# A two-layer transformer on one core: expert results added in the scan's first block, the rate chain moved, row scatters re-ordered, 64-row operands made 128

## Chip, cores and metric

The kernel runs on one core of one Trainium2 chip. The metric is device time in microseconds for one launch. Three runs of the kernel before gave 1234.3, 1237.77 and 1240.06 us; their median is 1237.77 us.

## What is computed

The input x is 8 sequences of 512 tokens of 128 float32 features (4096 tokens). Six sub-layers follow each other, each on the layer-normed x, and each is added back:

```python
x = x + 0.5 * top1_of_8_experts(norm(x))      # phase a0, hidden 256, gelu
x = x + linear_attention(norm(x))             # phase attention
x = x + 0.5 * top1_of_8_experts(norm(x))      # phase a1
x = x + 0.5 * (shared(norm(x)) + top2_of_8_experts(norm(x)))   # phase b0, hidden 512, silu
x = x + selective_scan(norm(x))               # phase mamba: gelu gate, 4-tap convolution, scan in chunks of 128 here
x = x + 0.5 * (shared(norm(x)) + top2_of_8_experts(norm(x)))   # phase b1, the weights of b0
```

Linear attention takes q = softmax over a head's 8 features, k = softmax over tokens, state = k'v for each head, out = q times state, a layer norm of out and a projection. The scan computes dt = softplus of a projection, rates = -dt*exp(A_log), their running sums and exponentials (the decays), a convolution of 384 channels with 4 taps, a parametric relu, and then for each head the chunk product and the carried state of 64 rows.

## The kernel before, in words

`X` (128 partitions x 32 tiles x 128) holds x for the whole launch, tile t and partition p being token 128t + p. Each phase is one or more blocks in which every engine has an instruction stream of its own, ordered by semaphores; a block ends when all engines are done. Batches (sequences) are four tiles of 128 tokens.

**Phases b0 and b1 (`moe`, with `shared`).** VectorE routes. GpSimd then scatters the 64 (choice, tile) pairs of rows to the sorted array `sorted_b` in HBM by indirect DMAs (`scatter`, L1098), 16 in flight. The work on sorted rows runs in NB = 71 blocks of 128 rows: SyncE loads block j (`rows_in`, needs scatter j + 7 landed, `AHEAD`), TensorE turns it (L654), multiplies up (L661, 8 passes) and down (L670, 8 passes), ScalarE activates and copies `y`, VectorE copies columns (L930), the block's weights (L924) and the destination numbers (`goes_to`, L933), and GpSimd scatters `y` back to `token_y` in HBM (`send_back`, L1104). `goes_to` of block j waits until the send-back of block j - 8 has landed, since there are eight buffers (`GROUP`). VectorE takes its instructions in order, so the column copy of the block behind waits too. On TensorE the shared expert (L607, L616) comes first. The order on GpSimd's queue is written out: scatters 0 to 24, and from then on send-back n - 24 (`LAG`) behind scatter n, up to scatter 63; then the rest of the send-backs. After that, SyncE loads the two results of each batch (`got`, L1067, 16 loads of 256 KB, rows of 512 bytes), GpSimd adds the first (L1134), VectorE the second (L1004), and in b0 VectorE takes the four statistics of the batch (L1010); in b1 SyncE sends each batch to the output (L1060).

**Mamba, first block.** VectorE normalises the statistics of all 32 tiles (`row_norm`, L193 to L207), then normalises each batch into `xw` (L215), up to two batches ahead. TensorE turns it (L1497), ScalarE copies it to `xT` (L1527), VectorE copies that to `xT_all` (L1561), TensorE computes dt (L1503) and the gate (L1508), and ScalarE applies gelu (L1532). The loop over batches is `stages`, with a hardware loop in its middle. When all batches are done, the rate chain runs alone (L1537 to L1593): three table loads on ScalarE, some fifteen small VectorE operations, two matmuls.

**Mamba, second block.** Stage j convolves batch j on TensorE (L1647, 36 passes) and scans batch j - 1: `spread` (L1671), `combine` (L1679 state, L1683 chunk product, L1687 carried state), `turn` (L1656), `pairs` (L1663). B and C have 64 rows each: `pairs` and the carried state read operands of 64 partitions, and the state's stationary operand `bs` is 64 columns wide. GpSimd makes the masked rates (`mask`, L1851) and the relu's sum (`leak`, L1864).

**Attention.** One stage holds the front of batch j and the back of batch j - 1. VectorE prepares, sums and scales q: bias (L1368), head maximum (L1369), subtraction (L1370), then after ScalarE's exponential the head sum (L1380), reciprocal (L1381) and multiplication (L1382, `q_ready`). TensorE turns q (L1219), computes the state (L1225) and the mix (L1237); ScalarE copies the mix to SBUF (L1305), VectorE takes its statistics (L1374).

The order of scatters and send-backs before:

```python
for n in range(W):
    scatter(n)
    if shared and n >= LAG:
        send_back(n - LAG)
```

Of the kernel before, what the change touches and what calls it, by code (L numbers as in the profile page):

```python
# [23 lines left out]
F32 = mybir.dt.float32  # L24
# [7 lines left out]
P = 128  # L32
# [15 lines left out]
PADS = 6  # L48
# [11 lines left out]
LAG = 24  # L60
# [3 lines left out]
BEHIND = 5  # L64
FIRST, LATER, EARLY = 2, 4, 6
# [29 lines left out]
def program(nc, x, consts, ints, vecs, rows, wqkvo, a_wg, a_w1, a_w2, b_wg, b_w1, b_w2, b_sw1, b_sw2,  # L95
            m_in1, m_dt, m_in2, m_in3, m_conv, out):
    ctx = ExitStack()
    with ctx:
# [366 lines left out]
        def moe(name, F, choices, func, wg, w1, w2, shared, final):  # L465
# [43 lines left out]
            if shared:  # L509
                tagged, rows_tagged, used_by_pool, sent = s2("tagged"), s("rows_tagged"), s("used_by_pool"), s("sent")  # L510
                result_loaded = [s(f"result_loaded{k}") for k in range(SLOTS)]
# [6 lines left out]
            with scope:  # L518
# [29 lines left out]
                got = [t(f"got{k}", [P, BT, D]) for k in range(SLOTS if shared else 0)]  # L548
# [35 lines left out]
                with nc.Block(no_gpsimd_drain=True) as block:  # L584
# [194 lines left out]
                    def _(v):  # L779
# [214 lines left out]
                        v.wait_ge(sh_added, BATCHES)  # L994

                        @turns(v, choices * BATCHES // SLOTS)
                        def _(i):
                            for k in range(SLOTS):
# [9 lines left out]
                                if k % choices == choices - 1 and not final:  # L1008
                                    for t_ in range(BT):
                                        v.bn_stats(one(stats, BT * b + t_), one(X, BT * b + t_))  # L1010

                    @block.sync
                    def _(sp):
# [42 lines left out]
                        if not shared:  # L1056
                            return
# [5 lines left out]
                        for n in range(choices * BATCHES):  # L1063
                            if n >= SLOTS:
# [3 lines left out]
                                         .rearrange("(t p) d -> p t d", p=P)).then_inc(result_loaded[n % SLOTS], 16)  # L1068
                        if final:
                            @turns(sp, BATCHES)  # L1070
                            def _(b):
                                sp.wait_ge(used, b + 1)
                                send(b)
                            sp.wait_ge(sent, 16 * BATCHES)

                    @block.gpsimd
                    def _(pool):
# [46 lines left out]
                        for j in range(W - LAG, NB):  # L1124
                            send_back(j)
# [11 lines left out]
        def attention():  # L1137
# [16 lines left out]
            with scope:  # L1154
# [8 lines left out]
                kbias, ksum, krec = ([t(f"{n}{p}", [P, 1]) for p in range(2)] for n in ("kbias", "ksum", "krec"))  # L1163
                kmax, head, means = t("kmax", [P, 1]), t("head", [P, BT * HEADS]), t("means", [P, D])
# [24 lines left out]
                with nc.Block(no_gpsimd_drain=True) as block:  # L1189
# [5 lines left out]
                    def _(pe):  # L1195
                        def stage(front, back):
# [18 lines left out]
                            if back:  # L1215
                                pe.wait_ge(q_ready, b + 1)
# [51 lines left out]
                    def _(act):  # L1268
# [14 lines left out]
                        def stage(front, back):  # L1283
# [19 lines left out]
                            if back:  # L1303
                                act.wait_ge(mixed, b + 1)
# [746 lines left out]
```

## Time and profile before

| | |
|---|---|
| the profiled execution | 1244.79 us, its span 1242.9 us |
| median of three runs | 1237.77 us |
| TensorE busy in the span | 904.5 us (73%) |
| VectorE, GpSimd, ScalarE busy | 672.3, 557.6, 495.6 us |
| mean granted TensorE clock | 0.872 of 2.4 GHz |
| b0, from the first scatter to the last send-back | 474.3 to 675.3 us |
| first loads of results in b0 to the first scan matmul | 676.7 to 746.9 us |
| scan | 746.9 to 944 us |
| b1, blocks of sorted rows | 1060.7 to 1215 us |

Times in the trace are microseconds from the span's start. PE is TensorE's matmuls, PEld its weight loads, DVE VectorE, ACT ScalarE, POOL GpSimd, SP SyncE. In a row of the timeline stand the start, the duration of the merged piece, the engine, the line, the output and inputs, how many instructions were merged, and in brackets how long the engine had been idle before it and what ended that.

### The profile page before, as it was taken

To read this page: it belongs to the slowest core of one execution; us is meant where nothing else is said; L and a number is where in the kernel's file an instruction comes from. 1 tells how busy PE (TensorE), PEld (TensorE's weight loads), DVE (VectorE), ACT (ScalarE), POOL (GpSimd) and SP (SyncE) were. 2 spreads that over 40 slices of the span, in tenths; PEclk is the share of its full clock that TensorE was granted. 3 is DMA by queue.
4 is the path that set the end of the run, shared out by engine and by line. 5 is a ranking of instruction groups with operands and counts; after the bars stand their busy time and mean duration, and the time that the engine had idled before them with its cause. 6 is when DMAs were issued, how large, how long until landed. Compare 5 with 4: busy or idle time off the path is not lost. (4 is left out here: it accounts for less than half of the span.)

```text
span 1242.9 us, 21964 instructions
## 1 busy us (share of the span) xinstructions
PE 904.5 (73%) x5928; PEld 756.7 (61%) x5929; DVE 672.3 (54%) x2383; ACT 495.6 (40%) x996; POOL 557.6 (45%) x561
## 2 busy tenths in 40 slices
PE   4028957755018869998896367999986799988891
PEld 3016745645007656897796356767765767987891
DVE  6773378874763464143343731877776660343443
ACT  4004535645004555353343144445432754443450
POOL 1017661100036725377764304767650025577754
PEclk9558978978558989999998587999986999999996
DMA  5944510000005502132222300000001002222227
GB/s 182 391 178 107 143 42 1 1 1 1 0 19 129 136 20 55 31 87 78 77 83 83 87 0 1 2 1 0 1 1 68 1 16 57 66 79 77 81 60 211
DMA packets 85322, 82.47 MB, mean 66 GB/s; under 512 B 12960, under 2 KB 76192, under 8 KB 83968
## 3 DMA queue, kind: packets, MB, share of 16 engines
q1 hardware_dynamic: 71936, 52.68, 15.4%
q0 software_dynamic: 13312, 28.91, 7.2%
q8 instruction: 33, 0.54, 0.2%
q14 instruction: 41, 0.34, 0.1%
HBM read 42.30 MB, written 39.25 MB: 66 GB/s over the span
## 5 line engine op out<-in xcount | busy, mean ns | idle before, releaser
L1104 POOL DMA_INDIRECT token_y<-b_y,b_goes_to x142 | 138.2, 973 | 98.8 <-ACT b_y L752 67.7
L661 PE MATMUL bank<-b_bxT,b_bw 128*128 128x128 f32 x1136 | 154.9, 280 | 24.5 <-DVE b_bxT L930 24.3
L661 PEld LDWEIGHTS bank<-b_bxT,b_bw 128*128 128x128 f32 x1136 | 137.8, 192 | 34.0 <-DVE b_bxT L930 33.7
L670 PE MATMUL bank<-w2B,b_hT 128*128 x1136 | 150.5, 276 | 0.0
L1098 POOL DMA_INDIRECT sorted_b<-xn,b_pos x128 | 126.3, 986 | 38.8 <-issue 36.5
L670 PEld LDWEIGHTS bank<-w2B,b_hT 128*128 128x128 f32 x1136 | 138.0, 192 | 0.7 <-issue 0.2
L745 ACT ACTIVATE b_hT<-bank 128x512 f32<-128x512 f32 x142 | 84.9, 598 | 113.6 <-PE bank L661 112.7
L930 DVE COPY b_bxT<-bank 128x128 f32<-128x128 f32 x142 | 40.9, 288 | 139.5 <-PE bank L654 139.4
L1098 POOL DMA_INDIRECT sorted_a<-xn,a_pos x32 | 31.0, 968 | 133.0 <-DVE a_pos L877 123.6
L752 ACT ACTIVATE b_y<-bank,b_gate_in 128x128 f32<-128x128 f32 x142 | 52.2, 368 | 58.7 <-PE bank L670 56.7
L924 DVE COPY b_bw<-w1B 128x512 f32 x142 | 62.6, 444 | 16.4 <-issue 12.2
L933 DVE TENSOR_TENSOR b_goes_to<-b_rows_in,b_spare 128x1 int32<-128x1 int32 x142 | 22.6, 159 | 85.5 <-DMA token_y<-b_y,b_goes_to 85.4
L745 ACT ACTIVATE a_hT<-bank 128x256 f32<-128x256 f32 x78 | 30.0, 384 | 90.7 <-PE bank L661 87.9
L616 PEld LDWEIGHTS bank<-sw2B,b_sh 128*128 128x128 f32 x512 | 59.4, 192 | 10.8 <-issue 10.8
L616 PE MATMUL bank<-sw2B,b_sh 128*128 128x128 f32 x512 | 60.0, 276 | 3.1 <-ACT xnT L722 1.6
L1098 POOL DMA_INDIRECT sorted_a<-xn,pos_a x32 | 31.4, 983 | 64.4 <-DVE pos_a L877 54.9
L930 DVE COPY a_bxT<-bank 128x128 f32<-128x128 f32 x78 | 22.7, 292 | 68.8 <-PE bank L654 63.6
L607 PE MATMUL bank<-xnT,sw1B 128*128 128x512 f32 x128 | 57.9, 595 | 1.4 <-ACT b_sh L718 0.5
L337 PE MATMUL bank<-table,xn 128*128 128x128 f32 x128 | 24.9, 329 | 44.7 <-ACT xn L328 44.7
L670 PE MATMUL bank<-w2A,a_hT 128*128 x312 | 53.1, 295 | 4.4 <-issue 3.2
L661 PE MATMUL bank<-a_bxT,a_bw 128*128 128x128 f32 x312 | 54.9, 303 | 1.6 <-DVE a_bxT L930 1.3
L596 PE MATMUL bank<-a_count,same_expert 128*128 128x3 bf16 x30 | 5.6, 186 | 67.1 <-DVE a_hits L813 67.1
(481 smaller groups left out, 2136.9 us busy)
## 6 DMA issues: line engine op xcount, KB each, us to landing
b_rows_in<-sorted_b SPq DMA_DIRECT2D x142, 65.0 KB, 1.9
b_got<-token_y SPq DMA_DIRECT2D x32, 256.0 KB, 5.4
a_rows_in<-sorted_a SPq DMA_DIRECT2D x78, 64.5 KB, 2.1
slot_y<-a_y SPq DMA_DIRECT2D x78, 64.0 KB
sorted_b<-xnT SPq DMA_DIRECT2D x4, 1170.0 KB, 19.6
w1B<-in_b_w SPq DMA_DIRECT2D x2, 2048.0 KB, 15.3
sorted_a<-xnT POOLq DMA_DIRECT2D x4, 645.0 KB, 16.3
slot_y<-xnT SPq DMA_DIRECT2D x3, 832.0 KB, 15.6
```

What stands on the lines that cost most here:

```text
L337: last = pe.transpose(bank[self.turn_banks[j % 2]][:, k * P:(k + 1) * P], xn[:, BT * j + k, 0:D], ident)
L607: pe.matmul(bank[SH_BANK[c]][:], sw1B[:, c * P:(c + 1) * P], xnT[:, b * SEQ:(b + 1) * SEQ], start=True, stop=True) \
L616: last = pe.matmul(bank[7][:, k * P:(k + 1) * P], sh[b % 2][:, c, k * P:(k + 1) * P], sw2B[:, c, :], start=(c == 0), stop=(c == NC - 1))
L661: last = pe.matmul(bank[2 + q][:, c * P:(c + 1) * P], bw1[k % DEEP][:, c * P:(c + 1) * P], bxT[q][:], start=True, stop=True)
L670: last = pe.matmul(bank[6 + q][:, 0:D], hT[q][:, c * P:(c + 1) * P], w2[:, bass.ds(e, 1), c, :], start=(c == 0), stop=(c == NC - 1))
L745: act.activation(hT[q][:], bank[2 + q][:, 0:F], func).then_inc(activated[q], 1)
L752: act.activation(y[k][:], bank[6 + q][:, 0:D], ACT.Copy, scale=gate_in[k][:]).then_inc(y_copied[q], 1)
L924: v.tensor_copy(bw1[k % DEEP][:].unsqueeze(1), w1[:, bass.ds(e, 1), :])
L930: v.tensor_copy(bxT[q][:], bank[q][:, 0:P]).then_inc(xT_copied[q], 1)
L933: v.tensor_tensor(goes_to[k][:], rows_in[k][:, D:D + 1].bitcast(I32), one(spare, GROUP * i + k), ALU.max)
L1098: pool.indirect_dma_start(sorted_x, bass.IndirectOffsetOnAxis(ap=pos[k][:, tile:tile + 1], axis=0), xn[:, tile, 0:ROW if shared else ROW_A ...
L1104: pool.indirect_dma_start(token_y, bass.IndirectOffsetOnAxis(ap=goes_to[j % GROUP][:], axis=0), y[j % GROUP][:], None) \
```

## The change

It does these things:

1. **Row scatters.** `LAG` goes; with `shared`, GpSimd issues 36 scatters first (`LEAD`), then for every five send-backs three scatters, until 64 are out.
2. **Results of b0.** The loads, both additions and the statistics leave b0's block. They stand in mamba's first block: SyncE loads four batches ahead (`LOADS`), GpSimd adds the first result, VectorE the second and takes statistics, in groups of 1, 2, 2 and 3 batches, each with a `row_norm` of its own. VectorE normalises two tiles of each batch and ScalarE the other two, ScalarE behind the gelu of the batch before. ScalarE writes the turned columns straight to `xT_all`. The hardware loop becomes straight code (`steps`).
3. **Layout of `token_y`** (b0 and b1). The ids are permuted so that a partition reads its four rows as one run of 2 KB.
4. **Rate chain.** It moves to the second block, on VectorE ahead of the stages; its two matmuls stand in stage 0 behind the third convolution, its exponentials on ScalarE there too. In stage 0 GpSimd's masks come behind `leak` and wait for the rates.
5. **Full operands.** `cT`, `carry`, `bs` and `bcT` are used with 128 partitions or columns; the lower half of `cT` is zero.
6. **Attention.** q is turned as soon as it is exponentiated. The reciprocal is kept (`qrec`), and VectorE multiplies the mix by it as it reads it from PSUM; ScalarE's copy of the mix and the multiplication of q go.

```diff
-LAG = 24
+LEAD = 36
+LOADS = 4
...
-                        for n in range(W):
+                        for n in range(LEAD if shared else W):
                             scatter(n)
-                            if shared and n >= LAG:
-                                send_back(n - LAG)
+                        if shared:
+                            scattered = LEAD
+                            for j in range(NB):
+                                send_back(j)
+                                while scattered < min(W, LEAD + 3 * (j + 1) // 5):
+                                    scatter(scattered)
+                                    scattered += 1
...
-                                pe.wait_ge(q_ready, b + 1)
+                                pe.wait_ge(q_exped, b + 1)
...
-                            if back:
-                                act.wait_ge(mixed, b + 1)
-                                act.activation(sequence(mix, b), tiles(bank[7][:]), ACT.Copy).then_inc(kept, 1)
...
+                                v.wait_ge(mixed, b + 1)
+                                wait(v, q_ready, b + 1)
+                                v.tensor_tensor(heads(sequence(mix, b)), bank[7][:].rearrange("p (h d) -> p h d", d=HD), by_head(qrec[r][:]), ALU.mult) \
+                                    .then_inc(kept, 1)
...
-                                front_own(v.reciprocal(head[:], head[:]))
-                                v.tensor_tensor(heads(qx[p][:]), heads(qx[p][:]), by_head(head[:]), ALU.mult).then_inc(q_ready, 1)
+                                v.reciprocal(qrec[p][:], head[:]).then_inc(q_ready, 1)
...
+                        for b in range(BATCHES):
+                            wait(sp, results_added, b - LOADS + 1)
+                            for c in range(2):
+                                sp.dma_start(got[b % LOADS][c][:], token_y[c * TOKENS + b * SEQ:c * TOKENS + (b + 1) * SEQ, :]
+                                             .rearrange("(p t) d -> p t d", p=P)).then_inc(results_loaded[b % LOADS], 16)
...
+                            pool.tensor_tensor(part, part, got[b % LOADS][0][:], ALU.add).then_inc(first_added, 1)
...
                             if back:
                                 b, r = back
                                 act.wait_ge(u_done, b + 1)
...
+                            if front and ahead_of(front):
+                                norm(j + 1)
...
+                                v.tensor_tensor(part, part, got[b % LOADS][1][:], ALU.add).then_inc(results_added, 1)
...
+                            row_norm(v, own, stats[:, part, :], rstd[:, part], shift[:, part], D, inner_scope, f"mamba_in{g}", scaled)
...
+                                        if not scan:
+                                            sum_rates()
+                                        spread(j, 0)
...
-                                    pe.matmul(bank[5][0:STATE, 0:INNER], bs[r][:, c, :], xdec[:], start=True, stop=True).then_inc(state_done, 1)
+                                    pe.matmul(bank[5][:, 0:INNER], bs[r][:, c, :], xdec[:], start=True, stop=True).then_inc(state_done, 1)
...
-                    carry = [tt(f"carry{k}", [STATE, INNER]) for k in range(2)]
+                    carry = [tt(f"carry{k}", [P, INNER]) for k in range(2)]
...
-                    cT = [tt(f"cT{p}", [STATE, SEQ]) for p in range(2)]
+                    cT = [tt(f"cT{p}", [P, SEQ]) for p in range(2)]
...
+                        for p in range(2):
+                            v.memset(cT[p][STATE:], 0.0).then_inc(pads, 1)
...
+def places():
+
+    tile = np.arange(2 * TILES)[None, :]
+    return SEQ * (tile // BT) + BT * np.arange(P)[:, None] + tile % BT
```

## Rows read from the trace of the kernel before

**Rows 1.** Busy time by stretch: scan and b1; x instructions; then clock, DMA share, GB/s
```profile
773.00:945.00 172.00, 162.05 (x790) 114.96 (x790) 132.04 (x222) 76.77 (x127) 106.80 (x85) 0.94 0.00 1
1091.00:1170.00 79.00, 66.61 (x539) 61.78 (x539) 29.18 (x127) 30.44 (x64) 60.46 (x64) 1.00 0.27 76
```

**Rows 2.** The chain that ended last, one step in b1: start, duration, what
```profile
1167.22 2.59 DMA token_y<-b_y,b_goes_to
```

**Rows 3.** Timeline of POOL in b0, send-backs 0 and 39
```profile
524.45 0.96 POOL L1104 DMA_INDIRECT token_y<-b_y,b_goes_to  x1 [18.19 <-ACT b_y L752]
...
624.94 0.96 POOL L1104 DMA_INDIRECT token_y<-b_y,b_goes_to  x1 [0.30 <-issue]
```

**Rows 4.** Timeline of PE in b0, the up products of blocks 2 and 3
```profile
523.60 1.06 PE L661 MATMUL bank<-b_bxT,b_bw 128*128 128x128 f32 x8
...
525.50 1.06 PE L661 MATMUL bank<-b_bxT,b_bw 128*128 128x128 f32 x8
```

**Rows 5.** Timeline of attention: its start, a steady stage, its last stage
```profile
176.59 4.59 POOL L1429 TENSOR_TENSOR X<-X,xn 128x512 f32<-128x512 f32 x4
...
177.42 6.74 DVE L1382 TENSOR_TENSOR attn_qx<-attn_qx,attn_head 128x512 f32<-128x512 f32 x1
...
226.09 0.35 DVE L1362 SCALAR_TENSOR_TENSOR attn_means<-bank,attn_krec,row 128x128 f32<-128x128 f32 x1 [0.53 <-PE bank L1225]
...
247.59 0.66 PE L1219 MATMUL bank<-table,attn_qx 128*128 128x128 f32 x4 [2.75 <-DVE attn_qx L1382]
```

**Rows 6.** Timeline of VectorE from b0's first result to mamba's first normalisation
```profile
681.24 0.69 DVE L1004 TENSOR_TENSOR X<-X,b_got 128x512 f32<-128x512 f32 x1 [11.01 <-POOL X L1134]
681.97 0.87 DVE L1010 BATCH_NORM_STATS2 stats<-X 128x6 f32<-128x128 f32 x4
...
698.26 0.22 DVE L193 TENSOR_TENSOR mamba_in_diff<-stats 128x32 f32<-128x32 f32 x1 [0.36 <-PEq L584]
...
702.12 2.14 DVE L215 TENSOR_SCALAR mamba_xw<-X,rstd,shift 128x128 f32<-128x128 f32 x8
```

**Rows 7.** Timeline of mamba's first block, its end, and the second block's first matmul
```profile
723.39 0.60 PE L1497 MATMUL bank<-table,mamba_xw 128*128 128x128 f32 x4
...
724.83 1.99 PE L1508 MATMUL bank<-win,mamba_xT 128*128 128x256 f32 x8
...
726.86 1.09 ACT L1532 ACTIVATE mamba_u<-bank 128x512 f32<-128x512 f32 x2 [1.59 <-PE bank L1508]
...
733.19 1.09 ACT L1532 ACTIVATE mamba_u<-bank 128x512 f32<-128x512 f32 x2 [2.08 <-PE bank L1508]
...
743.50 0.26 ACT L1545 ACTIVATE mamba_elast<-bank 128x128 f32<-128x128 f32 x1
...
746.93 0.76 PE L1647 MATMUL bank<-mamba_inputs_high,low_w 128*128 128x512 f32 x1 [4.21 <-POOL mamba_inputs_low L1880]
```

**Rows 8.** Groups of instructions by form: normalising one tile on ScalarE, mean ns
```profile
L328 ACT ACTIVATE xn<-X,shift,rstd 128x128 f32<-128x128 f32 x104 | 42.9, 483 | 14.3 <-DVE shift L311 14.2
```

**Rows 9.** Busy time by stretch: two microseconds of attention's projection
```profile
274.00:276.00 2.00, 0.76 (x4) 0.46 (x3) 1.97 (x8) 2.00 (x6) 0.00 (x0) 0.50 0.00 0
```

**Rows 10.** Timeline of PE in the scan, matmuls of full and of half operands
```profile
838.43 1.10 PE L1683 MATMUL bank<-xn 128*128 128x64 f32 x8
839.34 0.71 PE L1671 MATMUL bank<-mamba_masked,mamba_beyond 128*128 128x512 f32 x2
...
843.35 1.10 PE L1683 MATMUL bank<-xn 128*128 128x64 f32 x8
844.38 0.70 PE L1687 MATMUL bank<-mamba_carry,mamba_cT 64*128 64x256 f32 x2
845.01 0.66 PE L1656 MATMUL bank<-table,mamba_bcT 128*128 128x128 f32 x4
```

**Rows 11.** Busy time by stretch: loads of results in b1, reload of w1B
```profile
1226.00:1230.00 4.00, 0.00 (x0) 0.00 (x0) 1.38 (x2) 0.00 (x0) 3.10 (x3) 0.50 1.16 290
...
948.00:950.00 2.00, 0.00 (x0) 0.00 (x0) 1.90 (x8) 0.00 (x0) 0.00 (x0) 0.50 1.03 442
```

More of the change, by code:

```diff
@@ L1122, in _ @@
                             return
-                        for j in range(W - LAG, NB):
-                            send_back(j)
+                        if not final:
+                            return
                         pool.wait_ge(sh_added, BATCHES)
@@ L1487, in _ @@
                         clear_last_phase(sp)
+                        for b in range(BATCHES):
[3 more added lines that the diff above has]
+                                             .rearrange("(p t) d -> p t d", p=P)).then_inc(results_loaded[b % LOADS], 16)
+                    @block.gpsimd
+                    def _(pool):
+                        for b in range(BATCHES):
+                            part = X[:, BT * b:BT * (b + 1), :]
+                            pool.wait_ge(results_loaded[b % LOADS], 32 * (b // LOADS + 1))
+                            pool.tensor_tensor(part, part, got[b % LOADS][0][:], ALU.add).then_inc(first_added, 1)
                     @block.tensor
@@ L1549, in _ @@
                         own = Chain(v, "mamba_own")
-                        row_norm(v, own, stats[:], rstd[:], shift[:], D, inner_scope, "mamba_in")
-                        def stage(front, back):
-                            if front:
-                                j, p = front
-                                wait(v, columns, j - 1)
-                                for k in range(BT):
-                                    last = normed(v, xw[p][:, k, :], BT * j + k, one(X, BT * j + k))
-                                last.then_inc(normed_rows, 1)
-                            if back:
-                                b, r = back
-                                v.wait_ge(columns_copied, b + 1)
-                                v.tensor_copy(xT_all[:, bass.ds(b * SEQ, SEQ)], xT[r][:]).then_inc(all_columns, 1)
@@ L1563, in _ @@
-                        stages(v, stage)
-                        v.wait_ge(dt_done, BATCHES)
-                        y, y1, ln, den = (a[:] for a in small)
-                        v.tensor_scalar(y, dt_bank, 20.0, None, ALU.min).then_inc(dt_clipped, 1)
-                        v.wait_ge(dt_exped, 1)
-                        v.tensor_scalar(y1, y, 1.0, None, ALU.add).then_inc(dt_plus1, 1)
-                        v.wait_ge(dt_plus1, 1)
-                        own(v.tensor_scalar(den, y1, -1.0, None, ALU.add))
@@ L1750, in stage @@
                                     else:
+                                        if not scan:
+                                            decays()
                                         decay(j, 0)
@@ L1815, in finish @@
                                 v.bn_stats(one(u_stats, tile), one(u, tile)).then_inc(u_measured, 1)
+                            if scan and isinstance(g, int) and g == 0:
+                                v.wait_ge(decays_ready, 1)
                             for n in range(BT):
@@ L1848, in mask @@
                             def mask(b, c):
+                                if not scan:
+                                    pool.wait_ge(rates_split, 1)
                                 wait(pool, seg_done, BT * b + c - 1)
@@ L1871, in stage @@
                                         take_in(*ahead_of(conv))
-                                    if n >= 2:
+                                    if n >= 2 and scan:
                                         mask(j, n - 2)
@@ L1875, in stage @@
                                         leak(n)
+                                    if n >= 2 and not scan:
+                                        mask(j, n - 2)
                         def take_in(j, p):
```

194 lines of the change are left out of this document (113 added, 81 removed).

## The prediction

> **What bounds the kernel now.** I read the windows by stage first, then the chain of waits, then the timelines of the stages that the change touches. No single engine bounds the launch; each stage has a limit of its own. In the second half of b1's blocks TensorE works at full clock but is busy only 66.6 of 79 us, and GpSimd issues 64 indirect DMAs [rows 1]; the chain of waits goes through GpSimd's queue there and ends with a landing of 2.59 us [rows 2]. In the scan TensorE is busy 162 of 172 us, VectorE 132 [rows 1]. Between b0 and the scan, VectorE and ScalarE work through chains while TensorE waits.
>
> **Row scatters (b0, b1).** Blocks 2 and 3 start 1.90 us apart on TensorE [rows 4]; that is the pace when nothing holds it. GpSimd needs from send-back 0 to send-back 39, 78 DMAs later, 100.5 us [rows 3]: about 1.275 us each once two tag copies of some 0.5 us are taken off. A pair of scatter and send-back thus costs 2.55 us against 1.90. At TensorE's pace send-back 39 would be due at 524.45 + 39 x 1.90 = 598.5; it came at 624.94, so GpSimd was 26.4 us late. The eight buffers allow some of this: block j can start when send-back j - 9 has landed and VectorE has copied on, 2.6 [rows 2] + 1.0 us after issue, against a start at 519.8 + 1.90j, which leaves 8.8 us of allowed lateness. The rest, 17.6 us, is TensorE's wait.
> Afterwards: 11 more scatters and a tag copy before send-back 0 cost 14.5 us and fit into the 18.19 us in which GpSimd waits for it [rows 3]. Then 8 DMAs per five blocks are 10.2 us against 9.5. At send-back 47 the lateness is 75 x 1.275 + 0.5 - 47 x 1.90 = 7 us, under 8.8. The last scatter is issued at 524.45 + 74 x 1.275 + 0.5 = 619.3; landing and the load behind it, 2.6 us each at most, end at 624.5, and block 56 is turned at about 625. So the wait is gone, with half a microsecond to spare: 17.5 us per phase, 35 in both. What is late next is that last scatter. Ends: 8 us per phase if stalls come back, 17.7 at best.
>
> **Full operands.** Eight passes of L1683 take 0.91 us to the next full matmul (838.43 to 839.34) and 1.03 to the first 64-row one (843.35 to 844.38); two 64-row passes of 256 columns take 0.63 us to the next full matmul, where full passes of 256 columns come every (1.99 - 0.38)/7 = 0.23 us, so 0.46 [rows 7, 10]. Entering costs 0.12, leaving 0.17. A full stage has seven excursions (three L1687, three L1679, one group of pairs), 2.0 us; eight stages, 16 us. The trace shows no scan without them: at most 16 us, at least 3 if VectorE (132 of 172 us) takes over. I take 11, nearer the upper end since TensorE was idle only 10 us. ScalarE's wider copy of `bs` (0.2 us per batch) lies beside; VectorE's operations on 128 instead of 64 partitions have the same columns.
>
> **Attention.** VectorE sets the stage. It waits 0.53 us for the state [rows 5], because q is turned late; that goes, in seven stages some 4 us with a smaller wait beside it. In the last stage TensorE waits 2.75 us for q [rows 5]; about 2.4 go. The multiplication is not saved but moved to PSUM's mix. The 6.74 us of L1382 at the start fall while GpSimd adds without a break [rows 5]; the next operation with two SBUF inputs will be held as long, so I count 0.5. Sum 6.5; ends 3 and 9.
>
> **From b0's results to the scan.** Removed: the rate chain. The last gelu ends at 734.28 and the first convolution starts 12.65 us later, of which only 3.2 follow the end of the block (743.76) [rows 7]. The pads get two memsets, say 0.4 us; 9.1 us leave. Put in: stage 0 now has masks behind `leak`, two sums on TensorE and a table load on ScalarE; the mask order delays the second mask by some 1.7 us. Net 7.4.
> The first block is the doubtful part. Before, from the first result added by VectorE (681.24) to the last gelu 53.0 us pass. After, SyncE issues a block switch later (0.7 us). VectorE then takes for group 0 one addition and four statistics (1.6 us), the norm chain (3.86 us for 32 tiles [rows 6], 3.4 for few) and 0.6; for group 1 another 3.3 + 3.4. Batch 1 is turned at about 695.5. From there ScalarE sets the pace: its share of norm j + 1 stands behind gelu j - 1, which waits for TensorE. A period is 3.4 us of TensorE (723.39 to 726.82), 1.09 of gelu, 2 x 0.48 of norm [rows 7, 8] and 0.1: 5.5 us, against 3.3 before. Six periods, 3 us for the clock at the start (TensorE is idle before, level 1.2 GHz) and the last batch end the block near 738.3; GpSimd's additions hold VectorE 1.5 more: 739.8, 5.5 us later than before. With one more stretch at 1.2 GHz this part nets 1 us. Ends: -10 and +7.
> First the row: a VectorE operation with two SBUF inputs took 6.74 us beside GpSimd's additions [rows 5]. The Trainium skill (SBUF — State Buffer, SBUF: two separate sides) says that the two engines share a port pair as an exclusive lock, so the loser is held for whole instructions. By that rule, the trace agreeing, all eight additions could fall on VectorE's chain and the block end 10 us later instead of 1.5; mostly they fall beside statistics, so I stay with 1.5.
>
> **Results of b1 (tail).** The loads ran at 290 GB/s in rows of 512 bytes; the reload of w1B in long runs at 442 [rows 11]. 4 MB take 14.5 us at the first rate, 9.5 at the second; GpSimd's eight additions (1.26 us and more) then set the pace. I take 3; ends 0 and 5. The Trainium skill (DMA: Bandwidth & Descriptors, Specifications) gives 512 bytes as enough for line rate; by that the tail would gain nothing, and the total be 3 us less.
>
> **Sum.** 35 + 11 + 6.5 + 1 + 3 = 56.5 us. The profiled execution, 1244.8 us (span 1242.9), becomes 1188.3. It lies 7 us above the median; from the median, 1237.8 - 56.5 = 1181 us. Its own range is 1170 to 1192.
>
> **Rivals.**
> (a) The scatters come too late after all: 0.5 us of margin is little, and each stall of TensorE shifts all later blocks. If only half of the wait goes, 1181 + 17 = 1198. For: a DMA every 1.275 us leaves 7 of 8.8 us used. Against: the lateness never passes the limit in the count above.
> (b) The serial first block drops TensorE's clock. In attention's projection, with TensorE idle about 2 us at a time, the granted clock fell to 0.50 [rows 9], which is 1.2 GHz. TensorE's 3.4 us of a period would near double, 2.7 to 3.4 us more; seven batches less the stretch already counted make some 19: 1200. Against: other stretches with shorter gaps kept 1.00.
> (c) VectorE takes over in the scan, drains were hidden: 3 instead of 11, 1189.
> (d) Slower: wider waits in the scan drop its clock. At 1.2 GHz TensorE's 162 us would near double, so each microsecond of matmul at that level costs about another. The loss passes the gains of 56.5 us when more than 57 us of the scan's matmuls run there; at 75 us, 1181 + 75 = 1256. Against: the clock was 0.94 there with 10 us of idle time [rows 1].
> (e) The chain is not on the path: the send-backs are hidden anyway and b keeps its time: 1216. Against: the idle time and the chain of waits.
>
> **How the numbers follow.** Forecast 0.60, (a) 0.13, (b) 0.13, (c) 0.08, (e) 0.04, (d) 0.02. The range 1165 to 1202 takes in the forecast's bounds on the fast side (scan 16, attention 9, transition 7) and (a), (b), (c). About 0.5%, 6 us, is what a measurement of this kernel tells from no change: faster 0.96, same 0.02, slower 0.02.
>
> **What would show it.** Right: VectorE's wait for landed send-backs near zero and 132 us from the first to the last send-back; gaps of 0.91 and 0.46 us where 1.03 and 0.63 stood, a scan stage of 20.5 us instead of 22; ScalarE's gelu at 5.5 us intervals in the first block and the rate chain's operations beside the first convolution; loads of results above 350 GB/s. Wrong: SyncE waiting for scatters 60 to 63, granted clock 0.5 in the first block, or VectorE ending TensorE's waits in the scan.

## The result and the profile after

The changed kernel takes 1200.8 us (median of four runs, 1198.0 to 1206.6), the kernel before 1238.9 us beside it; the ratio is 0.9704, with a 95% interval of 0.9659 to 0.9749. It is faster by 38 us. The forecast was 1181 us: 18 us of the 56.5 did not come, and 1200.8 lies above the forecast's own range (1170 to 1192) and just under the upper end of the wide one (1165 to 1202). The profiled execution took 1200.9 us, its span is 1199.1 us, 43.8 less than that of before.

Five landmarks cut the span into stretches that can be compared one by one: the first send-back of b0, its last, the first matmul of the first convolution, the first row scaled behind the scan, and the first and last send-back of b1. Times in us; the column of the forecast is the prediction's own term.

| stretch | before | after | change | forecast |
|---|---|---|---|---|
| start to first send-back of b0 | 524.5 | 516.5 | -8.0 | -6.5 |
| send-backs of b0 | 149.9 | 132.1 | -17.8 | -17.5 |
| last send-back to first convolution | 72.6 | 83.7 | +11.1 | -2.7 |
| convolution and scan | 201.7 | 192.3 | -9.4 | -9.3 |
| to the first send-back of b1 | 116.5 | 116.5 | 0 | 0 |
| send-backs of b1 | 151.5 | 133.7 | -17.8 | -17.5 |
| last send-back to the end | 26.3 | 24.4 | -1.9 | -3 |

(The forecast splits its transition into +2.7 us gained up to the convolution and 1.7 lost in stage 0, which the scan's stretch holds beside the 11 of full operands.)

**Send-backs.** Timeline of POOL in b0, the first, one in the middle, the last; then SyncE's wait:

```profile
516.49 0.96 POOL L1106 DMA_INDIRECT token_y<-b_y,b_goes_to  x1 [4.01 <-ACT b_y L755]
...
589.06 0.96 POOL L1106 DMA_INDIRECT token_y<-b_y,b_goes_to  x1 [0.30 <-issue]
...
648.61 0.96 POOL L1106 DMA_INDIRECT token_y<-b_y,b_goes_to  x1 [0.30 <-issue]
```
```profile
SPq L1026 <- DMA sorted_b<-xn,b_pos: 46.9, 27, 3.4
```

VectorE's waits for landed send-backs in the whole launch (total us, times, longest), and the weight loads of TensorE's up products in b0 and b1 (count, busy us, mean ns, then the idle time before them and what ended it), before, then after:

```profile
DVE b_goes_to L933 <- DMA token_y<-b_y,b_goes_to: 85.4, 57, 2.1
...
L661 PEld LDWEIGHTS bank<-b_bxT,b_bw 128*128 128x128 f32 x1136 | 137.8, 192 | 34.0 <-DVE b_bxT L930 33.7
```
```profile
DVE b_goes_to L936 <- DMA token_y<-b_y,b_goes_to: 4.2, 6, 1.1
...
L664 PEld LDWEIGHTS bank<-b_bxT,b_bw 128*128 128x128 f32 x1136 | 138.1, 192 | 1.0 <-DVE b_bxT L933 1.0
```

GpSimd waits 4.01 us for block 0 where it waited 18.19 [rows 3]: the eleven scatters went there. The 71 send-backs take 132.1 us, 1.89 us per block, which is TensorE's own pace [rows 4]. VectorE's wait for landed send-backs is nearly gone, and with it TensorE's wait for the columns, 34.0 us before and 1.0 after. SyncE now waits for scatters, 46.9 us in 27 times. In b0 TensorE does not feel it, as the loads run far enough ahead. In b1 it does once: at block 56, whose load comes behind the last scatter, TensorE waits 1.2 us.

**The same windows as in [rows 1]**, moved by 24 us, which is how much earlier the scan ends and b1's send-backs begin:

```profile
749.00:921.00 172.00, 154.12 (x812) 125.29 (x812) 139.45 (x226) 81.69 (x134) 112.73 (x92) 0.93 0.00 1
1067.00:1146.00 79.00, 77.81 (x696) 77.44 (x695) 37.81 (x170) 39.50 (x82) 60.61 (x63) 1.00 0.30 84
```

In b1 TensorE is busy 77.8 of 79 us where it was 66.6. In the scan it does more instructions in less busy time.

**Mamba's first block.** Timeline from the first addition to batch 3's products, and batch 7's:

```profile
655.39 1.26 POOL L1515 TENSOR_TENSOR X<-X,mamba_got 128x512 f32<-128x512 f32 x1 [5.82 <-DMA mamba_got<-token_y]
656.68 0.69 DVE L1578 TENSOR_TENSOR X<-X,mamba_got 128x512 f32<-128x512 f32 x1 [12.16 <-POOL X L1515]
...
658.91 3.91 POOL L1515 TENSOR_TENSOR X<-X,mamba_got 128x512 f32<-128x512 f32 x3 [0.42 <-DMA mamba_got<-token_y]
659.09 1.12 DVE L199 TENSOR_SCALAR mamba_in_var<-mamba_in_var 128x4 f32<-128x4 f32 x1
...
660.45 1.11 DVE L201 TENSOR_SCALAR mamba_in_seed<-mamba_in_seed 128x4 int32<-128x4 int32 x1
661.60 1.25 DVE L204 TENSOR_TENSOR mamba_in_newton<-mamba_in_seed 128x4 f32<-128x4 f32 x1
...
674.72 1.11 PE L1526 MATMUL bank<-table,xn 128*128 128x128 f32 x4 [8.03 <-ACT xn L1548]
...
677.20 3.76 PE L1537 MATMUL bank<-win,w1B 128*128 128x256 f32 x8
...
681.00 1.08 ACT L1561 ACTIVATE mamba_u<-bank 128x512 f32<-128x512 f32 x2 [3.22 <-PE bank L1537]
...
681.97 0.87 ACT L1548 ACTIVATE xn<-X,shift,rstd 128x128 f32<-128x128 f32 x2
...
682.89 1.12 PE L1526 MATMUL bank<-table,xn 128*128 128x128 f32 x4 [1.93 <-ACT xn L1548]
...
724.86 1.97 PE L1537 MATMUL bank<-win,w1B 128*128 128x256 f32 x8
```

Three things are to be seen. Three short operations of VectorE's first chain (0.16 us each elsewhere) take 1.11 to 1.25 us while GpSimd adds. TensorE ends batch 0's products at 680.96; only then gelu runs, only then ScalarE's two tiles of batch 2 are normalised, and only then batch 2 is turned: TensorE idles 1.93 us, and as long before each later turn. And its products take 3.76 us, where they took 1.99 [rows 7]: the granted clock is 0.50 there, the level of 1.2 GHz. From batch 1 on the turns come 8.2, 8.2, 6.2, 8.2, 6.9 and 6.9 us apart; below, the time from one turn to the next is called a period. The clock in the window of batch 0's products, and in that of the whole block, from the first turn to the last gelu (the clock is the third number from the end):

```profile
674.00:682.00 8.00, 6.23 (x20) 4.98 (x20) 7.42 (x30) 3.56 (x7) 1.26 (x1) 0.50 0.24 69
...
665.00:728.00 63.00, 41.62 (x160) 32.74 (x160) 26.44 (x104) 20.69 (x41) 3.79 (x3) 0.64 0.08 26
```

### The profile page after: what moved, and what is told of

Its sections match the earlier page's. It is cut to its first block and busy times, and to the rows that moved or that the text cites. A ratio compares the mean times of both kernels' runs of the same rounds, so it can differ in the third digit from the quotient of the medians.

```text
span 1199.1 us, 21911 instructions
## 1 busy us (share of the span) xinstructions
PE 880.7 (73%) x5928; PEld 760.1 (63%) x5929; DVE 682.8 (57%) x2415; ACT 499.2 (42%) x1004; POOL 555.1 (46%) x561
## 5 line engine op out<-in xcount | busy, mean ns | idle before, releaser
L664 PE MATMUL bank<-b_bxT,b_bw 128*128 128x128 f32 x1136 | 150.0, 275 | 0.6 <-DVE b_bxT L933 0.6
```

The lines of the kernel that those rows point to most:

```text
L664: last = pe.matmul(bank[2 + q][:, c * P:(c + 1) * P], bw1[k % DEEP][:, c * P:(c + 1) * P], bxT[q][:], start=True, stop=True)
```

## The experiments

All are made from the changed kernel, except where it is said. "From addition to gelu" is the time from VectorE's first addition of a result to the end of the last gelu of the first block: 53.0 us before, 71.3 after.

### ScalarE's norm in front of the gelu

```diff
+                            if front and ahead_of(front):
+                                norm(j + 1)
                             if back:
                                 b, r = back
...
                                 last.then_inc(u_ready, 1)
-                            if front and ahead_of(front):
-                                norm(j + 1)
```

> The changed kernel with ScalarE's share of norm j + 1 in front of gelu j - 1 in the first block, nothing else. Theory (the order on ScalarE made the first block slow): the transpose of batch j + 1 no longer waits for a gelu, so TensorE goes from batch to batch at 3.4 to 3.6 us once its clock is at 1.00, and the clock stays there; the last gelu then ends 15 us earlier than the changed kernel's 71.3 us after VectorE's first addition (10 to 20; the norm chain of the third group, done 35 us after that addition, and three batches of 3.4 us set the floor), and the whole is 1201 - 15 = 1186 us. Rival (VectorE's four norm chains, held by GpSimd's additions, set the block): periods stay above 5.5 us in the later batches and the gain is under 4 us, 1197 to 1201.

1179.3 us; ratio to the kernel before 0.9544 (0.9515 to 0.9574). From addition to gelu 49.5 us, 21.8 less; the whole gains 21.5. Timeline of PE, turns and products:

```profile
676.01 1.11 PE L1526 MATMUL bank<-table,xn 128*128 128x128 f32 x4 [8.04 <-ACT xn L1548]
...
678.48 3.76 PE L1537 MATMUL bank<-win,w1B 128*128 128x256 f32 x8
682.04 1.06 PE L1526 MATMUL bank<-table,xn 128*128 128x128 f32 x4
...
687.94 0.60 PE L1526 MATMUL bank<-table,xn 128*128 128x128 f32 x4
...
691.00 0.60 PE L1526 MATMUL bank<-table,xn 128*128 128x128 f32 x4
...
704.16 1.97 PE L1537 MATMUL bank<-win,w1B 128*128 128x256 f32 x8
```
```profile
688.00:707.00 19.00, 18.13 (x117) 16.16 (x115) 6.16 (x30) 12.94 (x27) 0.00 (x0) 1.00 0.00 1
```

Behind batch 1 no turn has an idle time in front of it any more, the clock is 1.00 from 688 us on, and from batch 3 on the batches come 3.1 us apart. The theory holds, and its size (15 us, 10 to 20) was too small. VectorE's chains set when batch 1 is turned, 18.3 us after the first addition; they do not set the rest of the block.

### Filling TensorE's idle time, order kept

```diff
                                 last.then_inc(u_done, 1)
+                                for k in range(8):
+                                    pe.matmul(bank[6][:, 0:INNER], columns_of(b)[:, (k % BT) * P:(k % BT + 1) * P], win2[:], start=True, stop=True)
```

> The changed kernel with eight more 256-column matmuls into an unused bank after each batch's matmuls of the first block; their result is not read. The order on ScalarE stays. Theory (the idle 2 us per batch drop TensorE's clock, and that is part of the loss): the granted clock of the block is 1.00 after the first batches, the periods fall from 6.2 to 8.2 us to 5.5 to 6, and the block ends 7 us earlier: 1194 us. Rival (the clock does not follow this work, or these 16 us of matmuls stand in the way): periods of 8 us and more, the block as long or up to 10 us longer, 1201 to 1211 us.

1203.8 us, ratio 0.9741 (0.9711 to 0.9771), not to be told from the change. Each theory had a part of it: the clock was at full speed from the turn of batch 2 on, but eight matmuls take 3.62 us, more than the idle time, and every period from there on was 6.5 us; from addition to gelu 71.6. The run did not separate order from clock. Four matmuls (`range(4)`) do:

> The changed kernel with four more 256-column matmuls into an unused bank after each batch of the first block (eight took 3.62 us at full clock and stood in the way: every period was 6.5 us at clock 1.00). Four take 1.8 us, less than TensorE's wait for gelu and norm (1.09 + 0.87 us). ScalarE's order stays. Theory (order and clock each cost a part): clock 1.00 from the third batch on, periods of 5.2 to 5.5 us against 6.2 to 8.2, the last gelu 61 to 63 us after VectorE's first addition against 71.3, and 1191 us in all; what is left to the version with the norm in front (49.5 us) is then the order alone. Rival (the clock needs more than this, the fill does not hold it): level 0.5 in most batches, periods of 6.5 us and more, 1198 to 1202 us.

1192.7 us, ratio 0.9614 (0.9586 to 0.9641). Timeline of PE:

```profile
692.74 0.66 PE L1526 MATMUL bank<-table,xn 128*128 128x128 f32 x4 [0.21 <-ACT xn L1550]
...
694.04 1.97 PE L1537 MATMUL bank<-win,w1B 128*128 128x256 f32 x8
695.85 1.89 PE L1541 MATMUL bank<-win,w1B 128*128 128x256 f32 x8
697.95 0.66 PE L1526 MATMUL bank<-table,xn 128*128 128x128 f32 x4 [0.21 <-ACT xn L1550]
```

Periods of 5.2 us from batch 2 on, and 62.2 us from addition to gelu. Work that nobody reads makes the kernel 8 us faster, because the products take 1.97 us from batch 1 on instead of 3.6 to 3.8 in most. So of the 21.8 us between the change and the version with the norm in front, 9.1 are the clock (71.3 to 62.2) and 12.7 the order (62.2 to 49.5). The first of the two is known to some 2 us: in three more executions below whose first block has the order of the change, it took 69.6 to 70.9 us, and in a fourth 74.2, where the last products too ran at the low level.

### Both additions on VectorE

```diff
-                            pool.tensor_tensor(part, part, got[b % LOADS][0][:], ALU.add).then_inc(first_added, 1)
...
+                                v.wait_ge(results_loaded[b % LOADS], 32 * (b // LOADS + 1))
+                                v.tensor_tensor(part, part, got[b % LOADS][0][:], ALU.add).then_inc(first_added, 1)
                                 v.wait_ge(first_added, b + 1)
-                                v.wait_ge(results_loaded[b % LOADS], 32 * (b // LOADS + 1))
```

> The changed kernel with both additions of a batch's results on VectorE in the first block, none on GpSimd, so nothing of GpSimd holds VectorE's chains. Theory (the chains of the first two groups were held for 4.8 us in all, and everything behind them moves with them): the first transpose of batch 1 comes 13 us after VectorE's first addition instead of 18, the periods behind it stay at 6 to 8 us, and the whole gains 4 to 5 us: 1196 us. Rival (the later periods are set by ScalarE and the clock, and what is early at the start is lost in them): within 2 us of 1201. The rival that VectorE sets the whole block would make it slower, since it has eight additions of 0.69 us more: 1205.

1197.9 us, ratio 0.9679 (0.9652 to 0.9706), 3 us under the change; the two intervals overlap, so the profile decides. VectorE's first addition comes 1.6 us sooner after the last send-back, batch 1 is turned 15.2 us after that addition instead of 18.0, although VectorE now makes three more additions before it, and from addition to gelu it is 69.0 instead of 71.3. What holding VectorE costs is about 3 us here, net of the eight additions that moved.

With the norm in front as well:

> The norm in front of the gelu (that version: 1179 us) and both additions on VectorE (alone: 3 us less than the changed kernel). Theory (the lock between GpSimd and VectorE delays the first two groups, 2.8 us up to the first gelu and 1.6 at the first addition; nothing behind loses it, since TensorE is then never idle between batches): 1176 us, the first convolution 57 to 59 us after the last send-back against 61.6. Rival (the third group's chain of norms on VectorE becomes the bound, with eight more additions of 0.69 us in front): 1179 to 1182 us and an idle time of TensorE before the sixth batch.

1177.2 us, ratio 0.9502 (0.9479 to 0.9525). The time lies between the numbers of the two. Against the norm alone the intervals overlap, and the profile speaks for the rival: the first convolution comes 62.6 us after the last send-back, not 57 to 59 (61.6 with the norm alone). The start is quicker, then TensorE runs out of normalised batches and its clock falls. Timeline of PE:

```profile
681.59 0.60 PE L1520 MATMUL bank<-table,xn 128*128 128x128 f32 x4
...
690.04 1.12 PE L1520 MATMUL bank<-table,xn 128*128 128x128 f32 x4 [5.23 <-ACT xn L1542]
...
692.52 3.68 PE L1531 MATMUL bank<-win,w1B 128*128 128x256 f32 x8
```

### Three groups of norms; batch 0 multiplied early

Both versions have ScalarE's norm in front of the gelu as well.

```diff
-                    groups = ((0, 1), (1, 3), (3, 5), (5, 8))
+                    groups = ((0, 1), (1, 4), (4, 8))
...
-                            v.memset(cT[p][STATE:], 0.0).then_inc(pads, 1)
...
+                            pool.memset(cT[p][STATE:], 0.0).then_inc(pads, 1)
```

> The norm in front of the gelu (that version: last gelu 49.5 us after VectorE's first addition, first convolution 4.4 us behind it), with three groups of norms in the place of four, batches (0), (1 to 3), (4 to 7), and the two memsets of c on GpSimd, not on VectorE in front of the convolution. Theory (with the order mended, VectorE's chain to the last group, done 35 us after its first addition, is what holds the later batches; one chain of 3.4 us less brings the last group 3 us forward): the last gelu at 47 to 48.5 us, the convolution 3.3 us behind it, 2 to 3 us less in all, 1176.5 us. Rival (TensorE's low clock at the start and its 3.1 us per batch set the end, and the second group of three batches, 1.6 us later, delays them): the last gelu at 49.5 to 51 us, 1178 to 1180 us.

1180.2 us, ratio 0.9511 (0.9487 to 0.9534): the rival, and a little more than it said. The last gelu ends at 51.4 us, since batch 1 is turned at 20.5 instead of 18.3. The memsets on GpSimd bring the convolution to 3.7 us behind the last gelu, from 4.4. On top of that, TensorE multiplies batch 0 before it turns batch 1 (the two halves of its stage change places for j = 1):

> The version with three groups of norms, and in it TensorE multiplies batch 0 before it turns batch 1. Batch 1 was turned 20.5 us after VectorE's first addition, and TensorE had nothing to do for 10 us before that although batch 0 was ready; the low clock then made its first batches 6 us each. Theory (these 5 to 6 us leave the path, until the third group, ready 32 us after the addition, holds batch 4): the last gelu at 47 to 48.5 us instead of 51.4, and 3 us less than that version, 1176 to 1177 us. Rival (TensorE falls back to the low clock while it waits, and each batch costs 6 us again): the last gelu at 50 us or later, 1179 us or more.

1179.2 us, ratio 0.9520 (0.9492 to 0.9547), the rival again: 52.4 us. TensorE is idle between the early pieces, the low level lasts through the products of batches 0, 1 and 2 (3.6 to 3.8 us each; only 0 and 1 without the edit), and the time saved is given back. These four versions lie within the uncertainty of one another; all are faster than both kernels, and the exchange on ScalarE is the part that counts in each.

### Operands of 64 rows again

```diff
-                carry_dec = t("carry_dec", [P, INNER])
+                carry_dec = t("carry_dec", [STATE, INNER])
...
-                    bs = [tt(f"bs{p}", [P, BT, P]) for p in range(2)]
+                    bs = [tt(f"bs{p}", [P, BT, STATE]) for p in range(2)]
```

(and `cT`, `carry`, the operands of `pairs`, and the memsets, as they were before).

> The changed kernel with the scan's operands of 64 rows again (c, carry, b turned, their products), nothing else. Theory (entering and leaving a 64-row pass costs TensorE 0.12 and 0.17 us, seven excursions per stage): the gaps around them are 1.03 and 0.63 us again, the stretch from the first convolution to the first scaled row behind the scan grows by 11 us from 192.3, and the whole is 1212 us. Rival (the drains lay beside waits for VectorE and GpSimd): 3 us longer, 1204 us.

1207.1 us, ratio 0.9754 (0.9727 to 0.978). The stretch of convolution and scan is 202.7 us against 192.3, 10.4 longer. The medians are 6.3 us apart and the intervals overlap, so the stretch decides. The profiled executions are 7.7 us apart: this one came 2.8 us later to the first send-back, was 3.1 us quicker from the last one to the convolution (1.2 of it as the two memsets of `cT` are gone, so that the convolution starts 3.2 us behind the last gelu for 4.4) and 2.6 us quicker behind the scan, where the two kernels are alike. In the eleven profiles with full operands the stretch took 189.9 to 193.7 us, in the two of the kernel before 201.7, so undoing it costs 9.0 to 12.9. PE in a stage of the change, then in this kernel:

```profile
824.09 1.00 PE L1675 MATMUL bank<-xn 128*128 128x64 f32 x8
824.93 0.65 PE L1679 MATMUL bank<-mamba_carry,mamba_cT 128*128 128x256 f32 x2
825.41 0.60 PE L1648 MATMUL bank<-table,mamba_bcT 128*128 128x128 f32 x4
```
```profile
828.66 1.10 PE L1675 MATMUL bank<-xn 128*128 128x64 f32 x8
829.70 0.70 PE L1679 MATMUL bank<-mamba_carry,mamba_cT 64*128 64x256 f32 x2
830.33 0.66 PE L1648 MATMUL bank<-table,mamba_bcT 128*128 128x128 f32 x4
```

From start to start 0.84 and 0.48 us against 1.04 and 0.63: 0.20 us for going in, 0.15 for coming out. Seven such excursions would be 2.4 us per stage, some 20 us in eight stages; 10.4 show, so about half of it lay beside waits. The Trainium skill says that a change of tiling mode drains TensorE (TensorEngine Tiling (Array Packing), Key Properties); these two gaps agree with it and give its size here.

### The old order on GpSimd's queue

```diff
-                        for n in range(LEAD if shared else W):
+                        for n in range(W):
                             scatter(n)
+                            if shared and n >= LAG:
+                                send_back(n - LAG)
```

(with `LAG = 24`, and send-backs 40 to 70 behind the last scatter).

> The changed kernel with the old order on GpSimd's queue in both phases: 25 scatters, then one send-back behind each scatter. Nothing else. Theory (each pair of indirect DMAs, 2.55 us, is slower than TensorE's 1.90 us per block, and the buffers run out): from the first to the last send-back 150 us per phase again instead of 132 and 134, and 1201 + 35 = 1236 us. Rival (other parts of the change, such as the layout of the results, made the send-backs quicker): 132 to 140 us per phase, 1201 to 1215 us.

1237.1 us, ratio 0.9979 (0.9958 to 1.0): 36 us are the scatters' order, by itself. The send-backs take 149.7 and 150.5 us, for 132.1 and 133.7. Timeline of POOL in b0, first and last:

```profile
518.91 0.96 POOL L1106 DMA_INDIRECT token_y<-b_y,b_goes_to  x1 [18.25 <-ACT b_y L755]
...
668.62 0.96 POOL L1106 DMA_INDIRECT token_y<-b_y,b_goes_to  x1 [0.30 <-issue]
```

It also says what the rest of the change is worth: nothing that a measurement of the whole can show, since the first block eats it.

### The old layout of the results

```diff
-                                         .rearrange("(p t) d -> p t d", p=P)).then_inc(result_loaded[n % SLOTS], 16)
+                                         .rearrange("(t p) d -> p t d", p=P)).then_inc(result_loaded[n % SLOTS], 16)
...
-    return SEQ * (tile // BT) + BT * np.arange(P)[:, None] + tile % BT
+    return P * tile + np.arange(P)[:, None]
```

> The changed kernel with the old layout of the results (a partition reads four rows of 512 bytes, not one run of 2 KB), in both places where they are loaded. Nothing else. Theory (the loads run at 290 GB/s again): the sixteen loads of 256 KB of b1 take 14.5 us, longer than GpSimd's eight additions of 1.26 us, so from the last send-back to the end 26.3 us instead of 24.4, and the loads ahead of the first block delay VectorE's first addition by 0.5 to 1 us: 1203.5 us. Rival (GpSimd's additions set the tail either way): the tail within 0.5 us of 24.4 and the whole 1201 us.

1202.9 us, ratio 0.9712 (0.9689 to 0.9735); the whole can't tell 2 us, the stretch can: 26.4 us from the last send-back to the end against 24.4. The kernel before has 26.3 and 26.4 in its two profiles, the eleven profiles with the new layout 24.2 to 25.1, so the layout gives 1.3 to 2.2 us. Of the first block the theory was wrong: VectorE's first addition comes 8.1 us after the last send-back with either layout. GpSimd's additions and the loads of the change, and GpSimd's middle additions of this kernel:

```profile
1179.88 1.25 POOL L1141 TENSOR_TENSOR X<-X,b_got 128x512 f32<-128x512 f32 x1 [4.19 <-DMA b_got<-token_y]
...
1183.83 9.64 POOL L1141 TENSOR_TENSOR X<-X,b_got 128x512 f32<-128x512 f32 x6 [0.27 <-DMA b_got<-token_y]
```
```profile
1180.00:1188.00 8.00, 0.00 (x0) 0.00 (x0) 3.58 (x4) 0.00 (x0) 6.57 (x5) 0.50 0.97 347
```
```profile
1182.77 1.26 POOL L1141 TENSOR_TENSOR X<-X,b_got 128x512 f32<-128x512 f32 x1 [1.57 <-DMA b_got<-token_y]
...
1185.01 1.26 POOL L1141 TENSOR_TENSOR X<-X,b_got 128x512 f32<-128x512 f32 x1 [0.97 <-DMA b_got<-token_y]
```

With runs of 2 KB the loads come at 347 GB/s (284 in the same window with rows of 512 bytes), and from the third on GpSimd adds without a gap: the loads no longer set the tail, the additions do, at 1.6 us each where VectorE's fall beside them and 1.25 alone. With rows of 512 bytes GpSimd waits for each of the early loads.

### The old attention, and the kernel before once more

```diff
-                                pe.wait_ge(q_exped, b + 1)
+                                pe.wait_ge(q_ready, b + 1)
...
-                                v.reciprocal(qrec[p][:], head[:]).then_inc(q_ready, 1)
+                                front_own(v.reciprocal(head[:], head[:]))
+                                v.tensor_tensor(heads(qx[p][:]), heads(qx[p][:]), by_head(head[:]), ALU.mult).then_inc(q_ready, 1)
```

> The changed kernel with the attention phase of before (VectorE scales q before it is turned, ScalarE copies the mix), nothing else. Theory (q is ready later, so that TensorE turns it later and VectorE waits for the state, 8.0 us in all): the first send-back of b0 comes 8 us later than the changed kernel's 516.5, the rest is unmoved, 1209 us. Rival (something else ahead of b0 gave these 8 us): the first send-back where it is, 1201 us.

1199.6 us, ratio 0.9693 (0.9669 to 0.9717): no slower than the change. The first send-back is at 519.5, 3 us later, neither 8 nor 0. Hence the kernel before was profiled once more:

> The kernel before, unchanged, profiled a second time. The old attention in the changed kernel moved the first send-back of b0 by 3 us only (519.5 against 516.5), not by 8. Theory (the stages of attention gave some 2 us, and the rest of the 8.0 us between the two profiles is spread between executions in the stretches ahead, since the changed kernels had their first scatter of b0 anywhere from 463.6 to 470.1): the first send-back at 517 to 523 here, the state of the first and of the last batch of attention 61 us apart as before. Rival (the change did give 8 us there): the first send-back within 1.5 us of 524.4.

Its first send-back is at 521.4 us: 3 of the 8 us were only the profiled execution of before, which lay some 7 us over its median. The rest is spread too: in the kernels of this study whose code up to there is that of the change, the first send-back came anywhere from 513.8 to 520.2. Of the stretches in front of b0 only the one in attention follows the edit. From the state of the first batch to the sum over all mixed rows: 64.0 and 64.8 us in the two profiles of the kernel before, 65.6 with the old attention in the changed kernel, 62.0 in the change and 61.9 to 62.9 in the ten others that have its attention. Timeline of DVE in the change:

```profile
185.88 0.29 DVE L1369 TENSOR_TENSOR attn_state<-attn_means,table 128x128 f32<-128x128 f32 x1
...
230.86 0.35 DVE L1367 SCALAR_TENSOR_TENSOR attn_means<-bank,attn_krec,row 128x128 f32<-128x128 f32 x1 [0.20 <-PE bank L1233]
...
247.89 0.20 DVE L195 TENSOR_TENSOR attn_mix_total<-attn_mix_stats 128x32 f32<-128x32 f32 x1
```

Attention's part is worth 1.1 to 3.7 us, 2.4 between the means of the two groups; the times of the whole do not tell it from nothing.

## Why the prediction was wrong, step by step

**Row scatters: right, in mechanism and size.** 17.8 us per phase for 17.5, 132.1 us from first to last send-back for 132, and 36 us for 35 when the order alone is undone. The sign that I had named for rival (a), SyncE waiting for scatters, came (46.9 us), and it cost TensorE next to nothing: it was a poor sign. The half microsecond of margin at block 56 was enough in b0; in b1 TensorE waited there 1.2 us, and the send-backs took 133.7 us.

**Full operands: right in mechanism, and in size with a guess in it.** 11 was forecast; 9.4 us in the stretch and 1.5 lost in stage 0 make 10.9, and undoing them gives 10.4. That a 64-row pass costs time at both ends could be read off four start times of [rows 10], though the sizes are 0.20 and 0.15 for 0.12 and 0.17. The 11 itself was chosen between the bounds of 3 and 16, not worked out. Behind stage 0 the stages take 20.2 to 21.0 us for 20.5.

**Attention: mis-sized, 6.5 for about 2.4 us.** The wait of VectorE for the state was to go whole, 0.53 us in seven stages (3.7, taken as 4). It had this size in four stages of the seven only, and it fell to 0.20, since TensorE's state product comes only that much sooner; in the last stage it fell from 1.64 us to 0.01, for 2.4 forecast. The terms of the sum (4, 2.4 and 0.5) also make 6.9, not 6.5. The first send-backs of before and after are 8.0 us apart, which looked like a success until the second profile of before.

**From b0's results to the scan: this is the step that failed.** A net gain of 1 was forecast; 11.1 us were lost up to the convolution and 1.5 in stage 0, which is 13.6 us off. Its parts:
- The first block itself. The prediction had 57.9 us from addition to gelu, and 71.3 passed. It had seen that norm j + 1 stands behind gelu j - 1, and it had the right period at full clock (5.5 us; 5.2 when the clock is held up). So the order on ScalarE, worth 12.7 us, was in the forecast. Of the 13.4 us that came on top, the clock is 9.1: what the prediction left at 0.13 as rival (b) was the case, idle times of 1.93 us at every batch take the clock down to 1.2 GHz again and again (0.64 over the block). The stretch of attention's projection [rows 9] had shown that with the same 2 us; I set against it stretches whose gaps were shorter, though they were no such case. The other 4.4 us are the next point.
- VectorE held by GpSimd. Six operations of the chains took 1.11 to 1.25 us instead of 0.16 or 0.17, 6.0 us in all, five of them before batch 1 was turned, for 1.5 counted; it was turned 18.0 us after the first addition for 13.6 forecast. Freed of GpSimd, with three additions of 0.69 us more on VectorE, it came at 15.2. The Trainium skill's exclusive lock (SBUF — State Buffer, SBUF: two separate sides) was nearer than my discount: the trace agrees that an operation is held for about a whole addition (1.26 us), and it happened with six of the eight additions.
- The memsets took 1.03 us for 0.4, so the convolution starts 4.4 us after the last gelu where 12.65 passed [rows 7]; 8.3 us left for 9.1. The first addition came 1.2 us later after the last send-back than before, for 0.7. Stage 0 lost 1.5 for 1.7. So 13.4 + 0.8 + 0.5 us, less the 0.9 that the forecast had kept for one more stretch at 1.2 GHz and less 0.2 in stage 0, make the 13.6.

**Tail: 1.9 for 3.** The undone layout gives 1.9 as well. The loads gained nearly as forecast (347 GB/s, for 290 before and above 350 forecast), but GpSimd's additions took 1.6 us each beside VectorE's, not 1.26. The Trainium skill (DMA: Bandwidth & Descriptors, Specifications) has 512 bytes as the least for line rate; by that the layout would have given nothing. Here the measurement decides, with 347 against 284 GB/s and some 2 us for runs of 2 KB.

**Sum.** 35.6 + 10.9 + 2.4 - 12.6 + 1.9 = 38.2 us, against 38.1 between the medians. Forecast 56.5: the transition was off by 13.6, attention by some 4, the tail by 1. Rival (b) had the right mechanism; that its 1200 us is also the measured time is in part luck. It gave the clock 19 us, and holding the clock gives back 9.1; the rest of what was missing lies in the held chains, attention and the tail, none of which it names.

The range, 1165 to 1202, held the result by little, and only because it took in (a) and (b); the forecast's own, 1170 to 1192, did not hold it.

## What to carry to other kernels

When a serial chain over engines is put in place of a parallel one, price TensorE's work at the low clock level wherever it must wait some 2 us per turn, unless a row of the same kernel shows such waits at 1.00; and look first for what an engine could issue before it waits, as an exchange of two instructions was worth more here (21 us) than full operands, attention and layout together (15 us). A chain of short operations on VectorE beside additions on GpSimd can lose the length of an addition to each of them, however small its operations are: six of eight additions did so here. And compare two profiles only after a second one of the old kernel, or through stretches that begin and end at the edit: more than 5 of the 8 us that attention seemed to give were spread between executions.

## What was not expected of the hardware

- VectorE operations with a single SBUF input (L199, L201: 128x4) were held by GpSimd's additions as well, for 1.1 us, while four statistics on 128x128 beside an addition took their normal 0.87 us.
- Matmuls whose result nobody reads made the kernel 8 us faster, by holding the granted clock; and work moved forward into a time with gaps (batch 0's products) gained nothing, as it ran at the low level and so did the two batches behind it.
- A 64-row pass costs 0.20 us going in and 0.15 coming out at full clock.
